# Fillers on TensorE that read a preamble constant as fp32r in place of a bf16 tile of zeros

**Profile.** How to read it: one execution, slowest core, us unless ns; L and a number is a source line. 1 busy time by engine, 2 the same in 40 slices (tenths; PEclk the granted TensorE clock), 3 DMA queues, 4 the chain that set the end, 5 groups by cost and what they waited for, 6 DMA issues and landing times.

```text
span 69.2 us, 1312 instructions; the slowest of 8 cores (68.1 to 69.2 us)
## 1 busy us (share of the span) xinstructions
PE 65.1 (94%) x484; PEld 60.1 (87%) x484; DVE 47.2 (68%) x102; ACT 39.1 (56%) x67; POOL 39.3 (57%) x38
## 2 busy tenths in 40 slices
PE   3999999999999999999999999999999999999940
PEld 1277883599999999999999999999999999999930
DVE  1084248721898997999999999969997594640040
ACT  3502690699999978995096979393561933210000
POOL 4033007999999999999999999998000000000000
PEclk9999999999999999999999999999999999999998
DMA  0827899899999999999304030000000000000012
GB/s 0 232 66 133 297 400 308 303 265 334 332 345 336 348 342 348 295 345 329 133 9 152 25 132 0 0 0 9 0 0 0 0 0 0 0 9 0 0 65 87
DMA packets 4758, 10.34 MB, mean 150 GB/s; under 512 B 784, under 2 KB 1552, under 8 KB 4752
## 3 DMA queue, kind: packets, MB, share of 16 engines
q1 hardware_dynamic: 4464, 10.00, 45.2%
q10 hardware_dynamic: 288, 0.26, 1.1%
HBM read 9.99 MB, written 0.26 MB: 148 GB/s over the span
## 4 chain that ended last, share of the span: by engine, by line
PE 91%; DVE 3%; POOL 1%; issue 1%
PE gu_ps L382 50%; PE out_ps L396 25%; PE out_ps L407 4%; PE gu_ps L300 3%; PE gu_ps L314 3%; PE gu_ps L321 3%; PE out_ps L339 1%; PE out_ps L307 1%; POOL rstd L725 1%; DVE xn L552 1%; DVE stats L535 1%; PE out_ps L328 1%; DVE y_sb L715 1%; PE out_ps L348 0%; DVE zeros L669 0%
## 5 line engine op out<-in xcount | busy, mean ns | idle before, releaser
L382 PE MATMUL gu_ps<-xnt_s,gu_s 128*128 128x256 f32 x288 | 36.4, 284 | 0.0
L382 PEld LDWEIGHTS gu_ps<-xnt_s,gu_s 128*128 128x128 f32 x288 | 35.2, 192 | 0.0
L721 POOL TENSOR_TENSOR gu_s<-gu_raw,gu_s 128x512 fp32r<-128x512 f32 x24 | 33.4, 1428 | 0.0
L396 PE MATMUL out_ps<-down_s,hid_s 128*128 128x256 f32 x144 | 18.6, 283 | 0.0
L396 PEld LDWEIGHTS out_ps<-down_s,hid_s 128*128 128x128 f32 x144 | 17.9, 192 | 0.0
L439 ACT CAST gu_s<-gu_raw 128x1024 fp32r<-128x1024 f32 (+1 forms) x13 | 12.6, 979 | 0.0
L532 DVE TENSOR_TENSOR down_s<-down_raw,down_s 128x512 fp32r<-128x512 f32 x12 | 11.8, 1008 | 0.0
L480 ACT CAST hid_s<-gu_ps 128x512 fp32r<-128x512 f32 x10 | 5.9, 587 | 7.5 <-DVE gu_ps L662 7.5
L470 ACT ACTIVATE gu_ps<-gu_ps 128x512 f32<-128x512 f32 x10 | 5.9, 590 | 5.2 <-PE gu_ps L382 5.2
L654 DVE TENSOR_TENSOR gate_w<-gu_ps,cw 128x512 f32<-128x512 f32 x10 | 6.8, 680 | 2.2 <-ACT gu_ps L470 2.2
L662 DVE TENSOR_TENSOR gu_ps<-gu_ps,gate_w 128x512 f32<-128x512 f32 x10 | 7.0, 698 | 1.0 <-PE gu_ps L382 0.8
(11 more groups left out here) (72 smaller groups left out, 42.4 us busy)
## 6 DMA issues: line engine op xcount, KB each, us to landing
gu_raw<-in_gu SPq DMA_DIRECT2D x11, 512.0 KB, 10.9
down_raw<-in_down SPq DMA_DIRECT2D x12, 256.0 KB, 10.8
gu_raw<-in_gu SPq DMA_DIRECT2D x2, 256.0 KB, 6.5
ctx_sb<-in_ctx SPq DMA_DIRECT2D x2, 128.0 KB, 3.9
x_sb<-in_x SPq DMA_DIRECT2D x1, 128.0 KB, 2.8
x_sb<-in_x ACTq DMA_DIRECT2D x1, 128.0 KB, 3.0
out<-y_sb SPq DMA_DIRECT2D x1, 128.0 KB, 2.0
out<-y_sb ACTq DMA_DIRECT2D x1, 128.0 KB, 1.8
```

Source lines behind the costliest of these rows:

```text
L382: last = nc.tensor.matmul(out[:, tile * TOK:(tile + 1) * TOK], gu_weights(s, i, m, half, tile), xnt_s[:, j, m, :], start=(n == 0), stop=(n ...
L396: last = nc.tensor.matmul(out_ps[:, t, 0:H], hid_s[:, s % HID_S_SLOTS, i, at:at + P], down_part(s, j)[:, tile * H:(tile + 1) * H], start=( ...
L721: return nc.gpsimd.tensor_tensor(out, whole, hi.bitcast(F32), ALU.subtract)
```

**Old kernel.**

| what | before |
|---|---|
| time, median of 3 runs | 76.98 us |
| lowest and highest | 71.19 and 77.07 us |
| the profiled execution, its own time | 70.96 us |
| its span on the slowest core | 69.2 us |
| spans of the 8 cores | 68.1 to 69.2 us |
| PE busy (share of the span) | 65.1 us (94%) |
| PEld busy | 60.1 us (87%) |
| DVE busy | 47.2 us (68%) |
| ACT busy | 39.1 us (56%) |
| POOL busy | 39.3 us (57%) |
| PE's share of the chain that ended last | 91% |

**Reference program.**

```python
def attention(Q, K, V):                       # Q = layernorm(x), K = V = ctx_2048
    s = sigmoid(einsum('bdn,bdm->bnm', Q, K) / sqrt(128))
    return einsum('bvn,bnm->bvm', V, s)
x = x + attention(layernorm(x), ctx_2048, ctx_2048)        # x: 16 x 128 x 256
# mixture of experts on layernorm(x), added to x:
probs = softmax(x @ gate_weight.T); topv, topi = top_k(probs, 8)
# weights under 0.05 are dropped, the rest renormalized -> c_e
for w_gu, w_d, c_e in experts:                # 32 experts, inner size 96
    g, u = split(x @ w_gu.T, 2)
    acc = acc + (silu(g) * u) @ w_d.T * c_e[:, None]
```

**Change tried.** The tile of zeros, its store and its semaphore go. The fillers read a float32 constant 0.0 that the program's preamble has in SBUF as a column of 128 x 1, spread to 128 x 512 by a stride of zero and read as fp32r. Their number, size and place in the order stay.

```diff
-        zeros = sb("zeros", [P, 512], mybir.dt.bfloat16)
...
-        zeros_ready = sem("zeros_ready")
...
             def keep_warm(n, out):
 
                 for _ in range(n):
-                    nc.tensor.matmul(out, zeros[:, 0:P], zeros[:], start=True, stop=True)
-
-            pe.wait_ge(zeros_ready, 1)
+                    nc.tensor.matmul(out, zeros[:, 0:P], zeros, start=True, stop=True)
+
+            zeros = nc.const_aps.tensor(0.0, [P, 512], F32).bitcast(F32R)
             keep_warm(WARM_START, out_ps[:, 0, :])
...
-            nc.vector.memset(zeros[:], 0.0).then_inc(zeros_ready, 1)
```

**Outcome.** The edit cost 7.5% of the run time.

| what | after |
|---|---|
| time, median of 6 runs | 76.82 us (76.39 to 77.03) |
| the kernel before in the same rounds, 6 runs with the first three | 76.89 us (71.19 to 77.08) |
| ratio of the compared runs | 1.0746, 95% interval 1.0578 to 1.0914 |
| the profiled execution, its own time | 76.61 us |
| its span on the slowest core | 74.7 us |

The medians agree within 0.1 us, while the ratio says 7.5% slower. The comparison leaves out runs in which one die is disturbed and the other is not: it sets 76.61 and 76.88 us of after, where both dies look alike, against 71.19 and 71.65 us of before. So the question is what makes a run of 71 us and what one of 77 us.

A forecast was written before the change was run, and what follows sets the result against it. TensorE was taken as the path at the program's start, where the change acts. Terms of -0.15 us for the start, -0.05 for the clock and +0.02 for the filler gave about -0.2, so 76.8 us; range 70.5 to 77.4 us.

The forecast's parts named there:

- 76.8 us, practically no change: Whole kernel: about 0.2 us less time; chance of staying within 2% 0.91.
- So 0.1 to 0.2 us are gained: Program start: fillers start about 0.33 us earlier, but work behind them needs x, so 0.15 us entered the sum.
- If the clock also rises 0.33 us earlier: TensorE at the start: work at the lower clock shrinks by an estimated 0.15 us; 0.05 us entered the sum.
- +0.02 for the filler: Eight later fillers: only the last is on the chain; fp32r in place of bf16 costs at most 0.04 us.
- The rival that fp32r columns take two passes each: Six fillers last 2.56 us longer, time about 79.5 us; slower by over 2% had chance 0.06.

The follow-up runs named there:

- fp32r alone: Against the kernel before: fillers read the float32 constant as fp32r but still wait for VectorE's store of zeros; ratio 1.0013 (0.9984 to 1.0043).
- the early start alone: Against the kernel before: fillers read the constant's bytes as bf16 and wait for no store of zeros; 70.86 to 76.3 us in 6 runs, no ratio.

**Why the prediction was right in its median and wrong on the measured ratio.**

**The main cause of the measured outcome.** The 7.5% are granted clock, not the program. In all six measured runs of the changed kernel at least four cores had a mean granted clock of 0.84, with spans of 74.0 to 75.2 us. Two of the six runs of the kernel before took 71.19 and 71.65 us; in all runs whose clocks are on record such times (up to 72.75 us) occur only where no core's clock is lowered, and a run with cores at 0.84 took 76.3 us or more. The ratio of 1.0746 sets two runs of the one kind against two of the other. Run again beside the kernel before, the unaltered changed kernel measured 1.0032 (0.9959 to 1.0106), with times from 70.87 to 77.04 us. At clock 1.00 the mean spans were 68.82 us with the change and 68.81 us without, at the lower clock 74.72 and 74.74 us. The kernel before, set against itself, ran at both levels too, six times each.

**"76.8 us, practically no change", range 70.5 to 77.4.** The prediction started from the 76.98 us of the kernel before and took off 0.2 us. The median came at 76.82 us, and that is luck: all six runs had cores at the lower clock, while the same kernel, run again, had none in 5 of 12 runs and took 70.87 to 72.75 us in those. The compared ratio did not come out as no change. The step that failed is the reading of the two levels of the times of before, 71.19 and about 77 us. The prediction took them only as a reason for a wide range. It did not ask what makes them, nor what a handful of runs at unequal levels does to a ratio, and so put the clock of the matmuls behind the start at no difference without a reason: 77 over 71 us is 1.08, and on the traced core with the lower clock the gate/up matmuls alone took 40.4 us in place of 36.4 us.

**"So 0.1 to 0.2 us are gained" at the start.** The wait for the store of zeros went and the fillers start at 0.78 us, 0.41 us earlier than before (the prediction: 0.33). On the cores where x is there in time the first matmul on it moves from 3.73 to 3.47 us. On the others it waits for x, and starts at 3.7 to 4.2 us. The prediction took x's arrival from one core, 3.56 us; over all traced cores the statistics on x start between 2.91 and 4.26 us. The time is that of the slowest core, so a gain on the lucky cores alone does not reach it. This term was mis-sized: the cores' mean span moved by 0.01 us.

**"If the clock also rises 0.33 us earlier", worth 0.05 us in the sum.** The prediction estimated 0.15 us less work at the lower clock and entered 0.05 us without saying why. In these traces TensorE starts at the lower of its two levels, 1.2 and 2.4 GHz, and rises to the upper one before the attention matmuls; which one it has is read from durations, as in four matmuls of scores that take 1.9 us at the lower and 1.03 us at the upper level. On the core that set the time in a traced run of the changed kernel without a lowered clock it went the other way. TensorE was idle for 0.53 us between the fillers and x, and its first four matmuls of scores took 1.92 us where 1.03 us is their time at the upper level; that core's span was 70.0 us. Four traced cores, in three kernels, had such a gap of 0.52 to 0.65 us; on all four these matmuls took 1.83 to 1.92 us and the span was 69.8 to 70.2 us. Nine other traced cores got x as late (3.90 to 4.26 us) but with a gap of at most 0.45 us, and took 1.03 to 1.31 us for them, so on them a shorter gap did not delay the rise. Cores of 69.6 us or more at full clock were 9 of 100 with the change and 9 of 46 with the early start and bf16 fillers, against 10 of 450 with the kernel before and none of 90 with fp32r fillers that start late. Taking one filler from the kernel before brought them (12 of 102), and with a seventh filler in the changed kernel, on another chip, they were 2 of 95. Not all of them come from the late rise: of five that were traced, one lost 0.96 us later, in a wait for VectorE at the routing. The change's own cost, in five runs of it without a lowered clock, is an estimated 0.6 us (median 71.67 against 71.06 us in the same rounds); the interval of the ratio in these rounds includes 1, so that size is not settled.

**"+0.02 for the filler".** For the eight later fillers that holds: from the attention matmuls to routing are 4.72 us with fp32r fillers and, on core 0 of the profile of before, 12.97 - 8.26 = 4.71 us with bf16. The six at the start run at the lower level and were left out of the sum: they last 2.93 in place of 2.74 us and take back about 0.2 of the 0.41 us gained. With fp32r fillers and the late start the runs without a lowered clock lie at 71.14 to 71.30 us.

**The rival that fp32r columns take two passes each, 79.5 us.** It did not come about: at the upper level six fp32r fillers end 3.20 us behind the start of the attention matmuls, and six bf16 ones (9.98 + 1.46 - 8.26 = 3.18 us) at nearly the same point.

**What stays open.** What decides whether a run's clock falls to 0.81 was not found. The changed kernel had it in 13 of 18 runs, the kernel before in 25 of 47 beside it and in 5 of 23 on another chip. There the changed kernel with a seventh filler had it in none of 12 runs, which speaks against the change as its cause. A small influence of the change on that share can't be excluded; an influence of the early start or of fp32r alone strong enough to lower the clock in every run is excluded: with the early start alone 5 of 6 runs kept the full clock, with fp32r alone 8 of 13.

**What to carry to other kernels.**

Before explaining a difference, look at each core's span and granted clock: if one execution has cores at 1.00 and at 0.84, compare like with like, and run the unchanged kernel against itself. Fillers in front of a load should end when the slowest core's data arrive, not when the median core's do: starting them 0.41 us earlier without adding one opened gaps of up to 0.53 us in the changed kernel. Where the time is that of the slowest of eight cores, a shift that helps half of them was worth nothing here.

**What the runs showed of the hardware.**

- The lowered clock came in neighbouring pairs of cores (0 and 1, 2 and 3, and so on) in every run that had cores at about 0.84, often in one pair alone. In the traced run it came between 10 and 11 us and stayed to the end, at 0.81. It cost about 6 us of span (74.7 against 68.8 us): matmuls went from 44 to 39 in 5 us, 11% fewer at a clock 19% lower.
- The profile's row of the granted clock does not show the rise from the lower to the upper level at the start. With the early start and bf16 fillers it reads 1.00 while four score matmuls take 1.83 us, and again when the next four take 1.03 us.
- fp32r fillers whose operands are a single column read with stride zero cost the same as bf16 ones from a tile at the upper level (six end 3.20 against 3.18 us behind the start of the attention matmuls), and about 7% more at the lower one (2.93 against 2.74 us for six).
